# First attention: one copy of the relative scores in DRAM for all batches in place of two

**Trace summary.** One profiled execution on the slowest core, in us unless ns is written; L12 is line 12 of the kernel. 1 busy time (PEld: TensorE's weight loads), 2 busy tenths in 40 slices (PEclk: granted clock), 3 DMA queues, 4 the chain that ended last, 5 costly groups with the idle time before them and its releaser, 6 DMA issues. The chain is left out here.

```text
span 677.4 us, 11653 instructions
## 1 busy us (share of the span) xinstructions
PE 597.3 (88%) x3488; PEld 392.8 (58%) x3488; DVE 489.7 (72%) x1473; ACT 391.7 (58%) x788; POOL 260.2 (38%) x221
## 2 busy tenths in 40 slices
PE   2788798888888788999999979999999997999997
PEld 1356566656656554555555646666666654667764
DVE  5376666776786768687876767788778864788764
ACT  1667576776766443334334557778877763554552
POOL 6144454644656465232333430100012040554543
PEclk9789899999999979999999999999999998999999
DMA  9899989889899030000000101111041100000000
GB/s 268 233 338 309 307 258 297 274 270 299 279 330 295 27 106 1 0 1 0 1 1 0 23 17 40 40 41 31 11 118 32 33 1 8 29 0 17 17 6 25
DMA packets 89788, 74.25 MB, mean 110 GB/s; under 512 B 5456, under 2 KB 86224, under 8 KB 89728
## 3 DMA queue, kind: packets, MB, share of 16 engines
q1 hardware_dynamic: 88576, 72.91, 35.8%
q0 software_dynamic: 144, 0.52, 0.2%
q10 hardware_dynamic: 1008, 0.08, 0.1%
HBM read 34.70 MB, written 30.41 MB: 96 GB/s over the span
## 5 line engine op out<-in xcount | busy, mean ns | idle before, releaser
L271 POOL TENSOR_TENSOR a_Tm<-a_T,a_rowmax 128x512 f32<-128x512 f32 x64 | 94.3, 1473 | 95.1 <-DVE a_rowmax L342 94.8
L1822 PE MATMUL bank<-m_s_xparts,m_s_parts 128*128 128x512 f32 x360 | 123.9, 470 | 1.3 <-PEq L1307 0.9
L916 DVE TENSOR_REDUCE a_nmax<-bank 128x2 f32<-128x512 f32 x128 | 87.5, 696 | 16.6 <-PE bank L1141 15.3
L1038 ACT ACTIVATE a_PT<-bank 128x512 f32<-128x512 f32 x128 | 73.5, 611 | 35.8 <-PE bank L1158 35.5
L1721 ACT ACTIVATE m_s_tanh<-bank 128x512 f32<-128x512 f32 x84 | 50.3, 598 | 73.1 <-PE bank L1822 71.7
L1631 DVE SCALAR_TENSOR_TENSOR m_s_gated<-m_s_tanh,bank 128x512 f32<-128x512 f32 x84 | 57.4, 683 | 45.0 <-ACT m_s_tanh L1721 44.9
L1822 PEld LDWEIGHTS bank<-m_s_xparts,m_s_parts 128*128 128x128 f32 x360 | 68.1, 195 | 37.4 <-issue 26.0
L1857 PE MATMUL bank<-m_s_hid,m_s_Wd 128*128 128x512 f32 x168 | 88.0, 609 | 0.2 <-POOL m_s_hid L1504 0.2
L342 DVE CUSTOM_DVE_ANT_0 a_T<-bank,a_tr 128x128 f32<-128x128 f32 (+1 forms) x256 | 75.5, 352 | 11.3 <-PE bank L591 9.5
L462 ACT COPY a_qe<-bank 128x512 f32<-128x512 f32 x96 | 55.1, 595 | 36.5 <-PE bank L580 29.3
L1495 POOL TENSOR_TENSOR m_s_xsparts<-m_s_xs,m_s_xsparts 128x512 fp32r<-128x512 f32 x32 | 41.0, 1282 | 75.4 <-ACT m_s_xsparts L1740 75.4
(11 more groups left out here) (158 smaller groups left out, 1120.4 us busy)
## 6 DMA issues: line engine op xcount, KB each, us to landing
relative_scores<-a_qe SPq DMA_DIRECT2D x32, 512.0 KB, 5.1
a_tr<-relative_scores SPq DMA_DIRECT2D x32, 512.0 KB, 5.8
relative_scores<-a_qe SPq DMA_DIRECT2D x32, 256.0 KB, 4.8
a_tr<-relative_scores SPq DMA_DIRECT2D x32, 256.0 KB, 4.0
a_kmask<-a_kst SPq DMA_DIRECT2D x64, 128.0 KB, 3.8
relative_scores<-a_mask SPq DMA_DIRECT2D x8, 512.0 KB, 6.6
a_ctxT<-in_ctxT_dram SPq DMA_DIRECT2D x16, 128.0 KB, 4.0
out_dram<-X SPq DMA_DIRECT2D x4, 256.0 KB, 2.3
```

The lines of the kernel that those rows point to most:

```text
L271: nc.gpsimd.tensor_tensor(Tm[:, g % 2, :, c], T[:, g % 2, :, c], rowmax[:, g % 2, t, :].unsqueeze(2).to_broadcast([P, HH, P * (t + 1)]), A ...
L916: nc.vector.tensor_reduce(nmax[:, g % 2, f // 2, c:c + QUAD + 1:QUAD], score_bank(u, f)[:].rearrange("p (h j) -> p h j", j=S), AX.X, ALU.m ...
L1038: nc.scalar.activation(PT[:, g % 2, f].rearrange("p j i -> p (j i)"), stb[f % 2][:], ACT.Exp, scale=SCALE).then_inc(pt_ready, 1)
L1822: ins = nc.tensor.matmul(to, parts[:, which, wp, i, :], x[:, xp, :], start=(n == 0), stop=(n == 2))
```

**Old kernel.**

| what | value |
|---|---|
| time, median of 3 (lowest to highest) | 675.64 us (675.3 to 680.23) |
| the profiled execution: time, span | 679.29 us, 677.4 us |
| PE busy | 597.3 us (88%) |
| DVE busy | 489.7 us (72%) |
| ACT busy | 391.7 us (58%) |
| POOL busy | 260.2 us (38%) |
| SyncE's queue of transfers | 72.91 MB, 35.8% of 16 engines' span |

**Task.**

```python
q = (einsum('bsd,ed->bse', layernorm(x), Wq) + bq)   # 16 heads of 8
k, v = ...                                            # from ctx_1024
QEr  = einsum('bhsd,ld->bhsl', q, Er)                 # Er: [256, 8]
Srel = _skew(QEr)                                     # row i moved left by 255 - i
attn = (einsum('bhsd,bhtd->bhst', q, k) + Srel) / sqrt(8)
attn = softmax(where(causal, attn, -inf))
x = x + einsum('bhst,bhtd->bhsd', attn, v)
```

**Modification.**

`relative_scores` loses its first dimension, so all batches use the same rows. The masked columns are written once, by four stores before the first batch in place of eight in all. A group's stores now wait for the previous batch's loads of that group, and only batch 0's loads wait for the masked columns, each for those of its own group.

```diff
-        mask_rows_out = [sem("mask_rows_out0"), sem("mask_rows_out1")]
+        mask_rows_out = [sem(f"mask_rows_out{g}") for g in range(G)]
...
-            def mask_rows(p, groups):
-
-                for g in groups:
-                    sp.dma_start(
-                        rel[p, HH * g:HH * g + HH, :, S:PITCH].rearrange("h (t i) l -> i (h t) l", i=P),
-                        mask[:].unsqueeze(1).to_broadcast([P, HH * IT, P])).then_inc(mask_rows_out[p], 16)
+            def mask_rows(g):
+
+                sp.dma_start(
+                    rel[HH * g:HH * g + HH, :, S:PITCH].rearrange("h (t i) l -> i (h t) l", i=P),
+                    mask[:].unsqueeze(1).to_broadcast([P, HH * IT, P])).then_inc(mask_rows_out[g], 16)
...
-            def rows_out(b, p, g):
-
+            def rows_out(b, g):
+
+                after(sp, tr_in[g], 16 * IT * b)
                 for t in range(IT):
...
                     sp.dma_start(
-                        rel[p, HH * g:HH * g + HH, P * t:P * t + P, l0:S].rearrange("h i l -> i h l"),
+                        rel[HH * g:HH * g + HH, P * t:P * t + P, l0:S].rearrange("h i l -> i h l"),
                         qe[:, n, :, l0:S]).then_inc(qe_out[n], 16)
...
-            def rows_in(b, p, g):
+            def rows_in(b, g):
...
-                sp.wait_ge(mask_rows_out[p], 16 * (G // 2 if b == 1 and g < G // 2 else G))
+                if b == 0:
+                    sp.wait_ge(mask_rows_out[g], 16)
                 after(sp, t_ready, 12 * (b - 1) + 3 * g + 3)
                 for t in range(IT):
                     i0 = P * t
-                    at = rel[p, HH * g, i0:i0 + 1, S - 1 - i0:S]
+                    at = rel[HH * g, i0:i0 + 1, S - 1 - i0:S]
...
             def scores_ahead(b, p):
-                rows_out(b, p, 0)
-                rows_out(b, p, 1)
-                rows_in(b, p, 0)
+                rows_out(b, 0)
+                rows_out(b, 1)
+                rows_in(b, 0)
                 keys(b, p)
-                rows_out(b, p, 2)
-                rows_in(b, p, 1)
-                if b == 1:
-                    mask_rows(1, range(G // 2, G))
-                rows_out(b, p, 3)
-                rows_in(b, p, 2)
-                rows_in(b, p, 3)
+                rows_out(b, 2)
+                rows_in(b, 1)
+                rows_out(b, 3)
+                rows_in(b, 2)
+                rows_in(b, 3)

             sp.wait_ge(mask_set, 1)
-            mask_rows(0, range(G))
+            for g in range(G):
+                mask_rows(g)
             sp.dma_start(X_tiles[:, IT:], x_tiles[:, IT:]).then_inc(x_in[1], 16)
-            mask_rows(1, range(G // 2))
             scores_ahead(0, 0)
...
-    rel = nc.dram_tensor("relative_scores", [2, H, S, PITCH], F32).ap()
+    rel = nc.dram_tensor("relative_scores", [H, S, PITCH], F32).ap()
```

**Estimate beforehand.** In the first attention PE, with hand-overs through DVE, POOL and ACT, was taken to set the pace, not DMA. 675.6 us less 2 us of ACT's store waits, nothing from the start and no added wait, gave 673.6 us, range 670.5 to 677.5.

**Effect.** Change in run time: -0.73%.

| kernel | time, median (lowest to highest) | profiled execution: time, span |
|---|---|---|
| before, 20 runs beside the changed kernel | 679.96 us (675.3 to 682.38) | 679.29 us, 677.4 us |
| changed, 20 runs | 674.07 us (671.36 to 678.56) | 676.96 us, 675.0 us |

The ratio changed to before is 0.9927, 95% interval 0.9909 to 0.9946: 5.0 us faster (3.7 to 6.2). The three runs of the kernel before that are shown ahead of the prediction are among these 20; their median, 675.64 us, is 4.3 us under that of all 20. So the ratio carries the result, not the difference from 675.64 us.

What follows compares the result with a forecast made beforehand.

Steps and rivals of the forecast that it cites:

- The four writes are worth nothing as DMA time, only as waits: First attention: dropping 2 MB of mask writes, about 6.5 us of DMA time, gains only where compute waits for transfers.
- The two writes before the first batch cost nothing: Two mask writes issued at 13.11 us, while first q and k are computed from landed data: nothing gained by dropping them.
- The wait that goes: ACT's copies into qe wait for stores 1.3 us in 45 to 70 us, 2.4 in 70 to 95; PE's 2.0 probably follows.
- The failing step: the size: First attention: of 3.7 us of ACT's waits for qe stores, 2 us counted on as the whole gain.
- SyncE held up to 5 us: Around 56 to 65 us: issuing two mask writes (2.99 us) and a 2.3 us wait leave SyncE's queue, up to 5 us.
- The new wait is free: A group's row stores wait for the previous batch's reads, issued well before and landing in about 5 us: costs nothing.
- The rival: stores into rows just read land late, and the kernel gets slower: Shared rows: ACT's store waits (6.9 us) double, 675.6 + 7 = 682.6 us; slower by over 1% given 0.05.

**Why the prediction was right in direction and kind, and a size too small.**

The main cause: two 512 KB mask writes inside batch 1's transfers came at a time when the DMA engines were already full (a share of 1.06 in 45 to 60 us). So four stores out of `qe`, the buffers into which ScalarE (ACT) copies the relative scores, went out 1.45 us later, the 512 KB ones landed in 6.3 us in place of 3.4, and ScalarE waited 2.41 us for a buffer in place of 0.24. Put back alone into the changed kernel, with the wait for them, the two writes took the whole gain: ratio to the kernel before 1.0006 (0.9982 to 1.0029) against 0.9927 (0.9909 to 0.9946) for the change.

The forecast time, 673.6 us, lies 0.5 us from the measured 674.07, and that closeness is luck. It was worked out as 2 us off the median of three runs, 675.64 us, which over 20 runs is 679.96. The forecast gain was 2 us and the measured one is 5.0.

- **The four writes are worth nothing as DMA time, only as waits.** The prediction forecast that 2 MB less, 6.5 us of DMA time, would show only where compute waits for a transfer. Right: what mattered was one wait of ACT and what PE made of it. PE's instruction at 72.8 us starts within 0.01 us in both kernels.
- **The two writes before the first batch cost nothing.** Right: with these two put back alone, the kernel took 0.9935 (0.9905 to 0.9966) of the time before, and the stretch of PE's work from the scores at 72.8 us to the next transposes of xn took 8.03 us, as in the changed kernel.
- **The wait that goes.** It named ACT's 2.4 us wait after 70 us for a qe store, and PE's wait behind it. Right: 2.41 us fell to 0.24. It also held the 1.3 us in 45 to 70 us for a candidate; that wait stayed, at 1.2 us.
- **The failing step: the size.** It counted on 2 us of the 3.7 us that ACT waits. The 2.41 us wait alone cost 3.4 us over that stretch (11.44 us before, 8.03 after). The idle time that went is near the 2 us: PE idled 1.97 us for the copy and 1.30 us for an exponent that ACT runs behind it, and 1.35 us of idle time stay in the changed kernel, so 1.9 go. What the sum left out is the clock, at 1.5 us: after the idle time the granted clock in 75 to 80 us was 0.66, and eight transposes took 1.92 us in place of 1.04. The timed gain is 5.0 us (3.7 to 6.2).
- **SyncE held up to 5 us.** The size was right (the loads of groups 2 and 3 went out at 64.74 us before and 59.80 after), but most of it did not reach ACT: the stores that ACT needs went out only 1.45 us later. Without anything waiting for the mask writes ACT still waited 2.43 us. With the same number of pieces but an eighth of the bytes, SyncE was held 2.52 us and the stretch stayed at 8.03 us; with all the bytes in few pieces SyncE was held 0.98 us and the stretch was 11.07 us. So the megabyte ahead of other work in the DMA engines cost time even where it hardly held SyncE. The Trainium skill, "DMA: Bandwidth & Descriptors", section "Queues, rings and completion order", says that each of the 16 engines takes descriptors in ring order. The traces agree in so far as the 512 KB stores behind the megabyte landed in 5.6 to 7.4 us, and without it in 3.4 to 3.9.
- **The new wait is free.** A group's stores now wait for the previous batch's loads of that group, and the prediction put this at nothing. Right: no wait of SyncE for a load of `tr` appears in the trace of the changed kernel, and its lead of 3.4 us at 84 us was still 3.36 us at 199 us. One row was misread on the way: the stores issued at 107.89 us are those of group 3, and those of group 2 went out at 104.70, still 20 us after the loads of groups 2 and 3.
- **The rival: stores into rows just read land late, and the kernel gets slower.** It did not happen. The 512 KB stores landed in 4.8 us at the median (5.1 us with two copies) and ACT's waits for stores fell from 6.9 to 5.0 us. The kernel with two copies and all mask writes before the first batch measured 0.9927 (0.9902 to 0.9952), the same as the shared copy.

What stays open: 3.4 us are located and 5.0 us were timed, with 3.7 as the lower end. In the one profile of each kernel the lead of 3.36 us at 199 us shrank to 0.32 us by 236 us, since PE idled 0.8 us longer there and the changed kernel's clock fell to 0.54 in 200 to 205 us; after that the lead grew to 2.4 us of span. So the clock after such a gap can shift a time by as much as the rest to be explained. The mean granted clock of single executions is on record for the changed kernel (20) and for another 35 of the kernel before, which were not run side by side. The changed kernel is 4.4 us faster by the means of these, and 3.7 us (0.7 either way, an estimate) at equal clock, in line with the 3.4 us located.

**What to carry to other kernels.**

Writes that depend on nothing belong ahead of the first full stretch of the DMA engines, however little they seem to weigh: here moving 1 MB out of it brought all that dropping 2 MB did. A small wait of a middle engine in a fixed order is to be priced at the consumer: add up every idle time of the bottleneck engine up to the next point where both orders meet, take off the idle time that stays without the wait, and add what its clock does after. Where the clock did not fall, the stretch between two such points agreed to 0.02 us in four kernels (8.03 to 8.05 us); where it did, two kernels with the same idle times were 1.25 us apart (11.44 and 12.69).

A second place of the same kind may stand in the changed kernel. Loads of expert weights, two of 768 KB, are issued at 189.49 and 189.96 us, the 512 KB stores right behind them land in 6.8 us, and ACT waits 1.57 and 2.00 us for stores at 198 to 201 us. No run here moved those loads.

**What the runs showed of the hardware.**

- Issuing depended on the pieces: two writes of 1,024 pieces each held SyncE 2.52 us (64 bytes a piece) and 2.56 to 3.27 us (512 bytes, three traces), two of 128 pieces of 4 KB each 0.98 us.
- Three of these traces have 1 MB of 512 byte pieces in front of the stores issued in 66 to 72.5 us, and the 512 KB ones among them landed in 6.3 to 7.4 us; with 1 MB of 4 KB pieces it was 5.6 us, and in the four without the megabyte 3.4 to 3.9.
- PE idle for 1.97 and then 1.30 us was followed by a granted clock of 0.66 over 5 us; idle for 2.23 us with 1.49 us just before it, by 0.54; idle for 0.56 and 0.79 us, by 1.00. In three kernels that idled 1.45 (before), 1.88 (two copies, writes early) and 1.10 us (writes put back with their wait) at the same place in batch 7, the eight transposes took 1.04 us; in three that idled 0.63 us (4 KB pieces), 0.97 us (writes put back before batch 0) and 1.58 us (writes put back in batch 1, not waited for) they took 1.91 us. The idle time alone did not tell which.
